# Weighed values head by head, projections in halves, and an even instruction count per round

**Trace summary.** One profiled execution on the slowest core, in us unless ns is written; L12 is line 12 of the kernel. 1 busy time (PEld: TensorE's weight loads), 2 busy tenths in 40 slices (PEclk: granted clock), 3 DMA queues, 4 the chain that ended last, 5 costly groups with the idle time before them and its releaser, 6 DMA issues. The chain is left out here.

```text
span 524.0 us, 20025 instructions; the slowest of 8 cores (521.6 to 524.0 us)
## 1 busy us (share of the span) xinstructions
PE 488.2 (93%) x7966; PEld 419.9 (80%) x7966; DVE 410.2 (78%) x721; ACT 425.2 (81%) x918; POOL 309.3 (59%) x288
## 2 busy tenths in 40 slices
PE   3857999999999999999999999999999898989996
PEld 1636998999989999899998999989898786845555
DVE  2877899899999999988999999999999644343442
ACT  3455698888988889888898888988888766799995
POOL 6565687855787657876578775887655100016630
PEclk9978999999999999999999999999999999989998
DMA  7936333433445433354333553435532200000000
GB/s 169 218 76 181 101 77 96 134 86 109 79 111 154 104 103 78 101 153 123 98 73 93 156 140 85 78 86 150 138 101 62 65 3 1 1 2 1 0 2 10
DMA packets 28283, 47.14 MB, mean 90 GB/s; under 512 B 5152, under 2 KB 7072, under 8 KB 28192
## 3 DMA queue, kind: packets, MB, share of 16 engines
q1 hardware_dynamic: 28192, 45.87, 34.4%
HBM read 20.29 MB, written 0.13 MB: 39 GB/s over the span
## 5 line engine op out<-in xcount | busy, mean ns | idle before, releaser
L1373 POOL TENSOR_TENSOR qk<-products 128x512 f32<-128x512 f32 x96 | 123.1, 1283 | 48.6 <-DVE xs_low L1019 36.9
L1379 POOL TENSOR_TENSOR qk<-qk,rnorm 128x512 f32<-128x512 f32 x96 | 98.5, 1045 | 50.1 <-ACT rnorm L762 50.1
L1071 DVE TENSOR_TENSOR products<-ps_gg,table 128x1024 f32<-128x1024 f32 x71 | 84.9, 1217 | 3.7 <-ACT square L753 3.7
L711 ACT ACT_TABLE_LOAD x53 | 68.0, 1283 | 1.7 <-PEq L1493 0.7
L1392 POOL TENSOR_TENSOR v_block<-v_block 128x514 f32<-128x514 f32 x21 | 24.3, 1157 | 72.8 <-ACT v_block L886 71.7
L1077 DVE TENSOR_REDUCE norm<-square 128x8 f32<-128x512 f32 x96 | 63.0, 676 | 0.6 <-ACT square L753 0.5
L1353 POOL TENSOR_TENSOR w_split<-raw,w_split 128x512 fp32r<-128x512 f32 x36 | 46.3, 1289 | 15.9 <-ACT w_split L735 15.9
L332 PE MATMUL ps_gg<-w_split,xs_high 128*128 128x512 f32 (+1 forms) x139 | 50.0, 360 | 4.5 <-issue 4.1
L753 ACT ACTIVATE square<-ps_gg 128x512 f32<-128x512 f32 x71 | 42.3, 596 | 8.0 <-PE ps_gg L334 8.0
L334 PE MATMUL ps_gg<-w_split,xs_low 128*128 128x512 f32 (+1 forms) x139 | 45.6, 328 | 2.2 <-issue 2.2
L419 PE MATMUL ps_s<-v_block,pT 128*32 128x128 f32 (+1 forms) x1824 | 47.3, 257 | 0.0
(11 more groups left out here) (246 smaller groups left out, 1253.3 us busy)
## 6 DMA issues: line engine op xcount, KB each, us to landing
v_block<-v SPq DMA_DIRECT2D x144, 128.0 KB, 2.4
raw<-in_wqkv SPq DMA_DIRECT2D x42, 256.0 KB, 4.5
tail<-in_tail SPq DMA_DIRECT2D x24, 272.0 KB, 4.7
v_block<-v SPq DMA_DIRECT2D x84, 64.0 KB, 2.0
v_block<-v_block SPq DMA_DIRECT2D x2, 512.0 KB, 10.3
qks<-in_qks SPq DMA_DIRECT2D x6, 128.0 KB, 5.8
tail<-in_last SPq DMA_DIRECT2D x4, 176.0 KB, 3.5
rope<-in_rope SPq DMA_DIRECT2D x1, 512.0 KB, 7.7
```

Of the source, the lines that this page charges most:

```text
L711: nc.scalar.preload_act_table_set(name)
L1071: nc.vector.tensor_tensor(products[:, c, :, :].rearrange("p k (h e) -> p k h e", e=E), heads(bank_of(s, c)).unsqueeze(1).to_broadcast([P, ...
L1373: nc.gpsimd.tensor_tensor(split(qk[:, c, :]), split(products[:, c, 0, :]), split(products[:, c, 1, :])[:, :, ::-1, :], ALU.add).then_inc(a ...
L1379: nc.gpsimd.tensor_tensor(part, part, rnorm[:, s % 2, c, :].unsqueeze(2).to_broadcast([P, 8, E]), ALU.mult).then_inc(scaled[c], 1)
```

**Starting point.**

| | before |
|---|---|
| median of 3 runs | 526.48 us (526.28 to 527.88) |
| profiled execution | 525.88 us, span 524.0 us |
| TensorE busy (matmul / weight load) | 488.2 us (93%) / 419.9 us (80%) |
| VectorE, ScalarE, GpSimd busy | 410.2 us (78%), 425.2 us (81%), 309.3 us (59%) |
| granted TensorE clock, slowest core | 0.984 |
| matmul instructions on TensorE | 7966 |
| instructions fetched, queue q8 | 64 packets, 1.05 MB |

**Computes.**

```python
x = ln(x + ssm(x))
for i in range(6):                       # width 128, 16 heads of 64, window 32
    q, k, v = split(shift(x) @ Wqkv[i])  # 128 -> 3 x 1024
    q, k = rotary(l2norm(q) * qs[i]), rotary(l2norm(k) * ks[i])
    sim = q @ k2.T * 8                   # each window of 32 sees itself and the one before: 64 keys
    x = (softmax(mask(sim)) @ v2) @ Wo[i] + x
    x = ffn(shift(x)) + x                # norm, 128 -> 2 x 341, gelu gate, 341 -> 128
x = ln(x + stack(x)); x = ln(x + attention1(x)); x = ln(x + ffn1(x))
```

**Modification.** The weighed values become one matmul per head over its own 64 rows; the output columns of a pair lie in the two halves of the score bank, and the scaling that follows puts them back in order. `v_block` needs no zeros but in its first window. Projections are issued in halves of 256 columns in every round after the first, three of the mask matmuls in two halves of the columns, and `fill` puts a few alignment instructions ahead of the first rounds. GpSimd splits weight chunk 3 ahead of the sines instead of between them.

```diff
--- before.py
+++ after.py
@@ -52,7 +52,8 @@
 MASKED = -1e30
 
 BEHIND = 6
-IN_HALVES = 3
+MASK_HALVES = 3
+FILL_PART, FILL = 32, {0: (7, 6, 5, 1), 1: (25, 24, 4), 2: (0, 31, 30, 4), 3: (1,)}
 
 LOG_EXP, TANH_EXP, GELU = "natural_log_exp_and_others", "exp_and_others", "gelu_and_others"
 
@@ -262,9 +263,7 @@
                 layer_tail(0)
                 scales(1)
                 sp.wait_ge(S["set_up"], 10)
-                for z in range(2):
-                    rows, other = slice(E * z, E * z + E), slice((1 - z) * CHUNK, (2 - z) * CHUNK)
-                    sp.dma_start(v_block[rows, 1, :, other], v_block[rows, 0, :, other]).then_inc(D["stored"], 16)
+
                 def window_values(s):
 
                     t, dst = s % TILES, v_block[:, s % 2]
@@ -288,8 +287,6 @@
                         if i + 1 < DEPTH:
                             scales(i + 1)
                         tail_piece(i + 1, 0)
-                    if s == 1:
-                        sp.wait_ge(D["stored"], 32)
                     window_values(s)
                     if i == 0:
                         tail_piece(1, s)
@@ -306,7 +303,7 @@
                 for h in range(2):
                     sp.wait_ge(S["c_normed"], 3 + h)
                     sp.dma_start(out[:, half_columns(1, h)], L["c_out"][:, half_columns(1, h)]).then_inc(D["stored"], 16)
-                sp.wait_ge(D["stored"], 64)
+                sp.wait_ge(D["stored"], 32)
 
             @block.tensor
             def _(pe):
@@ -326,7 +323,7 @@
                     if s % TILES == 0:
                         pe.wait_ge(w_low[c], s // TILES + 1)
                     g, part = claim((PROJECTS if s else FIRST)[c], read, s + 1), slice(c * CHUNK, (c + 1) * CHUNK)
-                    n = CHUNK // 2 if s > 1 and (s % 2 == 0) == (c >= 4) else CHUNK
+                    n = CHUNK // 2 if s else CHUNK
                     for lo in range(0, CHUNK, n):
                         own, dst = slice(part.start + lo, part.start + lo + n), g[:, lo:lo + n]
                         nc.tensor.matmul(dst, xs_high[:, s % 2, :], weights(s, 0)[:, own], start=True, stop=False, skip_group_check=n < CHUNK)
@@ -386,8 +383,11 @@
                             k = 0 if t == 0 and w == 0 else 1
                             for z in range(2):
                                 rows = slice(E * z, E * z + E)
-                                nc.tensor.matmul(heads(ps_s[W * w:W * w + W, z * CHUNK:(z + 1) * CHUNK]), ident_bf[rows, E * z:E * z + W], mask[rows, k:k + 1, :].to_broadcast([E, PAIRS, 2 * W]),
-                                                 start=True, stop=False, tile_position=(E * z, W * w), skip_group_check=True)
+                                n = PAIRS // 2 if 2 * w + z < MASK_HALVES else PAIRS
+                                for j in range(0, PAIRS, n):
+                                    lo = z * CHUNK + E * j
+                                    nc.tensor.matmul(heads(ps_s[W * w:W * w + W, lo:lo + E * n]), ident_bf[rows, E * z:E * z + W], mask[rows, k:k + 1, :].to_broadcast([E, n, 2 * W]),
+                                                     start=(j == 0), stop=False, tile_position=(E * z, W * w), skip_group_check=True)
                     for pair in range(4 * g, 4 * g + 4):
                         for w in range(WINDOWS):
                             for z in range(2):
@@ -411,13 +411,12 @@
                     if g == 0:
                         pe.wait_ge(v_in[s % 2], 16 * v_dmas(s))
                         claim("s", S["o_scaled"], s + 1)
-                    values = v_block[:, s % 2].rearrange("p w (z j e) -> p w j z e", z=2, e=E)
                     for pair in range(4 * g, 4 * g + 4):
-                        n = 1 if s % 2 and pair < IN_HALVES else 2
-                        for z in range(0, 2, n):
-                            for w in range(WINDOWS):
-                                last = nc.tensor.matmul(heads(ps_s[W * w:W * w + W, P * pair + E * z:P * pair + E * (z + n)]), pT[:, pair, W * w:W * w + W], values[:, w, pair, z:z + n, :],
-                                                        start=True, stop=True, tile_position=(0, W * w), skip_group_check=True)
+                        for w in range(WINDOWS):
+                            for z in range(2):
+                                rows, lo = slice(E * z, E * z + E), z * CHUNK + E * pair
+                                last = nc.tensor.matmul(ps_s[W * w:W * w + W, lo:lo + E], pT[rows, pair, W * w:W * w + W], v_block[rows, s % 2, w, lo:lo + E],
+                                                        start=True, stop=True, tile_position=(E * z, W * w), skip_group_check=True)
                     last.then_inc(weighed[g], 1)
 
                 def turn_output(s, g):
@@ -665,12 +664,22 @@
                     variance(1, 1)
 
 
+                def fill(place):
+
+                    for offset in FILL.get(place, ()):
+                        pe.addr_align(FILL_PART, offset)
+
+                fill(0)
                 mixer()
                 for p in range(SLOTS + BEHIND):
                     at(out_projection, p - 3, 0)
                     at(out_projection, p - 3, 1)
+                    if p == 1:
+                        fill(1)
                     at(turn, p - 1, 2)
                     at(turn, p - 1, 3)
+                    if p in (2, 3):
+                        fill(p)
                     at(turn_probs, p - 2, 0)
                     at(center, p - 3)
                     at(turn_probs, p - 2, 1)
@@ -1112,7 +1121,9 @@
                     dve.wait_ge(weighed[1], s + 1)
                     dve.wait_ge(S["rtotal_done"], s + 1)
                     after(dve, o_turned[1], s)
-                    nc.vector.tensor_tensor(heads(o_rows[:, :]), heads(ps_s[:, :]), rtotal[:, s % 2, :].unsqueeze(2).to_broadcast([P, H, E]), ALU.mult).then_inc(S["o_scaled"], 1)
+                    dst = o_rows[:, :].rearrange("p (j z e) -> p z j e", z=2, e=E)
+                    nc.vector.tensor_tensor(dst, ps_s[:, :].rearrange("p (z j e) -> p z j e", z=2, e=E),
+                                            rtotal[:, s % 2, :].rearrange("p (j z) -> p z j", z=2).unsqueeze(3).to_broadcast([P, 2, PAIRS, E]), ALU.mult).then_inc(S["o_scaled"], 1)
 
                 def add_attention(s):
                     dve.wait_ge(out_mm[1], s + 1)
@@ -1344,7 +1355,7 @@
                     for k, value in enumerate(EPS):
                         last = nc.gpsimd.memset(eps[:, k:k + 1], value)
                     last.then_inc(S["set_up"], 1)
-                    nc.gpsimd.memset(v_block[:, 0, :, :], 0.0).then_inc(S["set_up"], 1)
+                    nc.gpsimd.memset(v_block[:, 0, 0, :], 0.0).then_inc(S["set_up"], 1)
 
                 def split_weights(i, c):
 
@@ -1405,11 +1416,11 @@
                     split_next(p - 1, 0)
                     at(scale_heads, p - 1, 2)
                     at(scale_heads, p - 1, 3)
-                    at(add_sine, p - 1, 1)
+                    split_next(p - 1, 3)
                     if 0 < p < SLOTS:
                         pool.wait_ge(S["split_low"], p + 1)
+                    at(add_sine, p - 1, 1)
                     at(add_sine, p - 1, 0)
-                    split_next(p - 1, 3)
                     at(scale_heads, p - 1, 0)
                     split_next(p - 1, 1)
                     at(scale_heads, p - 1, 1)
```

**After the run.** The edit cost 8.0% of the run time.

The changed kernel takes 571.98 us (median of 4 runs) against 527.18 us before: a ratio of 1.0803, interval 1.0758 to 1.0848. The changed kernel is some 43 us slower; 518 us had been forecast.

A forecast was written before the change was run, and what follows sets the result against it. TensorE was taken to bound the kernel; a net 0.40 us per round over 24 rounds gave 9.6 us, less some 1 us returning as waits from VectorE's chain with TensorE: 518 us predicted, range 513 to 524.5 us.

The forecast's parts named there:

- 0.47 us per round: Weighed values: 128 small matmuls would take the scores' 1.49 us instead of 1.95 to 1.97, saving 0.47 us per round.
- VectorE never became the limit: Round loop: TensorE savings shorten a round unless VectorE, mean 14.98 us in 16.43, takes over; 1.45 us per round in hand.
- the argument about the supply of instructions: TensorE's rounds: about 371 matmuls instead of 310, denser, were expected to run without added gaps, judging by the scores.
- slow supply: TensorE's rounds: one more 0.76 us gap each would add 18 us, giving about 535 us; any slowdown was given 0.08.
- already run at that density without a gap: Scores: their 128 matmuls in 1.49 us were taken as better evidence than the 0.76 us gap.
- the earlier split of one weight chunk: Five layer borders: GpSimd's earlier split of weight chunk 3 was counted as nothing.
- the 0.40 us per round that was forecast: Whole round: net saving after 0.06 us for more halved projection chunks and a little for the split mask; 9.6 us over 24 rounds.
- The 0.76 us of idle time ahead of a projection: One round before the change: TensorE waited 0.76 us for nothing the profile names, possibly for the supply of instructions.

**Why the prediction was wrong.**

**The step that failed.** The forecast took 0.47 us per round out of TensorE's work, by replacing 64 to 88 large matmul instructions of the weighed values by 128 small ones. That duration held: the new weighed values take 1.48 us where nothing stops them (1.49 had been taken from the scores), and VectorE never became the limit. What failed was the argument about the supply of instructions. The forecast named slow supply as the way to about 535 us, and then set it aside because the score matmuls "already run at that density without a gap". They ran without a gap only at the place where they stood. TensorE's instructions come in blocks of 256, one packet of 16,384 bytes each, and what counts is where the ends of the blocks fall among the dense stretches. With 92 padding instructions put once into the kernel before, nothing else changed, those same scores stopped in 7 rounds (7.0 us in all) and the kernel took 539.94 us against 526.36, 5.0 us of it the padding itself.

Even the way that was set aside was sized too small: 0.76 us a round, 18 us in all, from a gap that was no wait for instructions (below), where the stops measured 37.1 us. Two smaller terms had been put at nothing. The 276 padding instructions had no term at all, and without them the kernel took some 7 us less; the earlier split of one weight chunk was counted as nothing and gave about 4 us. And the work itself shrank by less than the 0.40 us per round that was forecast: in 16 rounds at the full clock in both kernels, the round without TensorE's idle gaps is 0.22 us shorter on average.

**The main cause.** TensorE stands still at the end of an instruction block until the next one is there. In the changed kernel that is after 84 of the 128 matmuls of the weighed values, in nearly every round: 37.1 us in 21 stops, of the 43.4 us between the two profiled spans. Three things show it. In every stop of over 0.4 us in the rounds, in the changed kernel and six variants, TensorE went on 1.2 to 1.6 us after the end of an instruction packet. All these stops lie, to within two instructions, at a multiple of 256 instructions from each other; left out are the padding itself and one gap per layer that has another cause (below). And the stop moves as counted when only padding is moved: without the 276 padding instructions (256 and 20) it came after 94 matmuls instead of 84, at 565.02 us where the changed kernel took 571.98; with 128 more it left the weighed values and cut the scores after 101 of 128, at 581.81 us; with 64 more it lay in the transposes behind the scores, shorter, at 557.06 us.

The Trainium skill, page Runtime: NRT & Kernel Launch, section Instruction fetch mechanics, says that the memory of instructions is refilled in 16 KiB blocks of 256 instructions, the next one while the current one runs. The packets and the counted borders here agree. The section also holds the cost of a border to be mostly hidden; in these runs it was hidden at most borders and cost 0.5 to 2.7 us at those behind a dense stretch, and the measurement decides.

**Why here.** A round has 768 instructions after the change, exactly three blocks, so the borders fall on the same places in every round, and one of them has 168 instructions of weighed values ahead of it, run in 1.07 us. Before, two rounds together had 1280, five blocks; the weighed values were fewer and larger instructions, and in no round did a border lie where the next block came late. The closest packets ended 1.2 to 1.3 us ahead of their border, with nothing to spare. The packets did not become slower: in the rounds one took 1.21 us on average before and 1.15 us after. The even count, then, does not remove the stop, it repeats it.

**The rest of the change.** With the weighed values as before and all the rest of the change, the kernel took 551.74 us: 18.3 us of stops in 12 rounds, in the scores, although it has exactly as many matmuls as the kernel before. With the new weighed values alone in the kernel before it took 557.03 us, with stops that wander through the round. Neither half brings the loss by its matmul work; each shifts or fills the blocks, and the first of these two also brings the padding, 6.7 us of idle time in one place. The two losses, 26 and 31 us, do not add up to the 43, since each kernel has borders of its own.

**The account of the 43.4 us** between the two profiled spans, from the first mask matmul of each round. The first lies 3.7 us later and the next round is 4.3 us longer; padding instructions stand ahead of and in them. The 22 rounds that follow are 36.1 us longer (391.9 against 355.8), and the end 0.7 us shorter. Of the 36.1 us, the stops are 37.9 (0.8 of them in the scores); the shorter weighed values give back 10.3 (22 x 0.47) and the early weight split 4.1, the idle time of its five gaps in the kernel before. That leaves some 13 us. The clock has about 9 of them, by estimate: it was granted at 0.98, 0.98 and 0.97 in the three stretches of 100 us from 100 to 400 us, where it was 1.00 before, which is 7 us, and at 0.50 from 449.8 to 455.6 us, behind the last stop, which is up to 2.9 us more. It fell behind long stops, as from 216.6 to 220.9 us, where it was 0.63 after 1.9 us of standing still. The last 4 us, 0.2 per round, were not taken apart; the additional halves of projections and masks may lie there.

**A gap that was misread.** The 0.76 us of idle time ahead of a projection had been taken as a possible sign of slow instruction supply. It is something else, the wait for GpSimd's split of weight chunk 3: it comes only at the five layer borders, in the projection of that chunk, and in the kernel before the split ends 0.10 us before the projection starts at 211.43 us:

```profile
210.05 1.28 POOL L1353 TENSOR_TENSOR w_split<-raw,w_split 128x512 fp32r<-128x512 f32 x1
```

The same 0.10 us stands at all five such gaps of the kernel before, and at all five in each of the two other kernels that keep GpSimd's old order, through all shifts of the borders (3.8 us in 5 times with the new weighed values alone). The gap is absent in all that split chunk 3 first; the order alone was not run. What the early split gives is partly taken back: with the borders 64 instructions earlier, TensorE's first transposes at the layer borders waited for GpSimd's scaled heads instead, about 0.7 us each (8.8 us in 6 waits, against 5.1 us in one). In the changed kernel that second wait does not show.

**What stays open.** When exactly the next packet sets out. In the changed kernel it started 0.7 to 1.4 us behind a border that lay in the scores, 1.1 to 3.5 us behind one in the weighed values and 4.3 to 5.8 us behind one in sparser work, so it is not simply sent for when the matmul at the border starts.

**What to carry to other kernels.**

Before making TensorE's instructions smaller and more numerous, count them: loads, matmuls, semaphores and padding, in blocks of 256, and mark where the block ends fall. Here an end with 168 short instructions of the weighed values right ahead of it (84 matmuls with their loads) cost 0.8 to 2.5 us in 20 of 21 rounds, and with 104 ahead of it nothing in 21 rounds. When the round is a whole number of blocks, such a cost comes in every round. A dense stretch that runs freely in one kernel shows only that no block end lies badly in it; to learn whether a small gain or loss belongs to a change or to the shift that it causes, run the old kernel once with 64 or 128 padding instructions.

**What the runs showed of the hardware that was not expected.**

- A few dozen padding instructions, placed once, move this kernel by up to 25 us: the same changed code took 565.0 us with no padding instructions, 572.0 us with 276, 557.1 us with 340 and 581.8 us with 404.
- An instruction packet took 0.9 to 1.6 us, mostly, and TensorE went on 1.2 to 1.6 us after its end.
- A padding instruction of TensorE took 73 ns: 64 more of them lengthened one gap from 3.83 to 8.50 us.
- A stop of 1.9 us in a fully busy stretch was followed by 4.3 us at a granted clock of 0.63; the stops of 1.65 us at 235.7 us and 1.39 us at 252.7 us were not.
